# Order of the first transfers, flags and weight tiles, and six more unread products, in a macaron block on one core

### Which function is being tuned?

```python
def ffn(x, gate_w, up_w, down_w, gate_s, up_s, down_s):   # INTER = 704
    g = jnp.einsum('th,ih->ti', xf, gate_w) * gate_s
    u = jnp.einsum('th,ih->ti', xf, up_w) * up_s
    hdn = jax.nn.silu(g) * u
    return jnp.einsum('ti,hi->th', hdn, down_w) * down_s

x = x + 0.5 * ffn(layernorm(x), ...)
x = x + attention(layernorm(x), Wq, Wk, Wv, Wo)
x = x + 0.5 * ffn(layernorm(x), ...)
```

### Which lines change?

Only the orders change, in the first 25 us. SyncE issues the weights in the order rg0, rg1, rg2, rg3, rd0, rd1, with gs and us behind them, and the later transfers in another order. VectorE looks at the flags in the same order, and takes the first low part (`xl.f1.0.0`) after five flags and the second after `flags`. TensorE does one more `warm` ahead of the first transposes and one more behind them; the tiles `ga.1.0.0` and `ua.1.0.0` stand ahead of the flag's product; `g` and `u` are ended in another order, and four more `warm` stand behind them. In the rest of TensorE's order the pieces and their sequence are the same and only the numbers of banks 1 to 5 are exchanged, which makes up the length of the diff (left out but for one line of it; the last `warm`, much later, is renumbered from 13 to 19).

```diff
-warm.0@0 warm.1@0 warm.2@0 warm.3@0 warm.4@0 warm.5@0 warm.6@0 warm.7@0 warm.8@0 warm.9@0 warm.10@0 xT.f1.0.0@0 xT.f1.0.1@1 warm.11@2 flag@2 warm.12@3
-ga.1.0.1@3 ga.1.0.0@4 branch g.1.0.0 ua.1.0.0@5 g.1.0.1 u.1.0.0 ua.1.0.1@6 u.1.0.1 g.1.0.2@7 u.1.0.2@0 g.1.0.3@2 u.1.0.3@1 g.1.0.4@4 xT.f1.1.0@3
...
-st.3.1.3.1@01 st.3.1.5.1@64 warm.13@3h s.5.3.0.0@32 st.3.1.3.0@16 s.5.4.1.a@54 s.5.5.1.a@30 st.3.1.4.1@12 s.5.5.0.1@46 pv.3.1.1 st.3.1.6.a@02
...
+warm.0@0 warm.1@0 warm.2@0 warm.3@0 warm.4@0 warm.5@0 warm.6@0 warm.7@0 warm.8@0 warm.9@0 warm.10@0 warm.11@0 xT.f1.0.0@0 xT.f1.0.1@1 warm.12@7
+warm.13@7 warm.14@7 ga.1.0.0@2 ua.1.0.0@3 flag@4 ga.1.0.1@5 ua.1.0.1@6 branch g.1.0.0 u.1.0.0 g.1.0.1 u.1.0.1 warm.15@7 warm.16@7 warm.17@7 warm.18@7
+g.1.0.2@7 u.1.0.2@0 g.1.0.3@1 u.1.0.3@4 g.1.0.4@2 xT.f1.1.0@5 xT.f1.1.1@3 u.1.0.4@6 u.1.0.5@7 g.1.1.0@0 u.1.1.0@1 g.1.1.1@4 u.1.1.1@5 dn.1.0.0.0@2
...
+s.4.5.1.a@20 st.3.1.5.0@14 st.3.1.7.a@56 s.5.3.0.1@31 st.3.1.3.1@04 st.3.1.5.1@62 warm.19@5h s.5.3.0.0@51 st.3.1.3.0@46 s.5.4.1.a@32 s.5.5.1.a@50
...
-bn.f1.0.3 bn.f1.0.0 bn.f1.0.2 bn.f1.0.1 va.f1.0 flag.0 flag.2 flag.1 flag.4 flag.5 flag.3 flags xl.f1.0.0 flagint xl.f1.0.1 bn.f1.1.2 bn.f1.1.1
+bn.f1.0.0 bn.f1.0.1 bn.f1.0.2 bn.f1.0.3 va.f1.0 flag.0 flag.1 flag.2 flag.3 flag.4 xl.f1.0.0 flag.5 flags xl.f1.0.1 flagint bn.f1.1.2 bn.f1.1.1
...
-x00 x02 us rg0 rg2 rg1 rd0 rd1 rg3 wc0 gs x1 wc1 ds wc2 x2 wc3 x5 wc4 x3 rq wc5 md ro sin x4 mk sp x6 cos x7 on0 zw.0.0.0 on1 zw.0.0.1 ld00.0.0
+x00 x02 rg0 rg1 rg2 rg3 rd0 rd1 gs us wc0 ds wc1 x1 wc2 x2 wc3 rq wc4 ro wc5 x3 mk md x5 sin x4 sp x6 cos x7 on0 zw.0.0.0 on1 zw.0.0.1 ld00.0.0
```

More of the change, by code:

```diff
@@ L210 @@
[L210 to L237, removed]
@@ L242 @@
[L242 to L249, removed]
@@ L250 @@
-st.6.0.0.0@32 s.7.7.0.0@17 pv.5.1.2 st.6.0.1.0@04 st.6.0.1.1@37 s.7.6.0.1@25 qk.3.0.0.0@1 st.5.1.6.a@43 s.7.7.1.0@20 pv.6.0.0@7 st.6.1.1.0@54
-s.7.7.0.1@13 st.6.0.3.a@02 pv.5.1.3 s.7.6.1.0@51 st.6.0.2.a@40 s.7.6.1.1@36 s.7.7.1.1@21 st.6.1.0.0@05 qk.3.0.0.1@4 st.6.1.1.1@61 st.6.1.0.1@53
-s.8.6.1.0@20 pv.6.0.1 s.8.6.1.1@64 s.8.4.1.a@50 st.6.1.2.1@12 st.6.1.3.0@74 s.8.7.1.0@35 st.6.1.2.0@16 st.6.1.3.1@07 s.8.6.0.0@23 s.8.6.0.1@65
-pv.6.1.0@1 st.6.1.5.0@27 s.8.4.0.0@35 st.6.1.4.0@46 pv.6.1.1 s.8.4.0.1@07 st.7.0.0.1@36 st.7.0.0.0@54 qk.3.0.1.0@2 st.6.1.5.1@06 st.6.1.4.1@73
@@ L254 @@
-s.8.1.0.a@54 qk.3.0.1.1@0 st.6.1.7.a@27 st.6.1.6.a@65 s.8.2.0.0@34 pv.6.1.2 s.8.7.0.1@27 st.7.0.3.a@05 s.8.2.0.1@36 pv.6.1.3 st.7.0.1.1@45
-s.8.3.0.0@70 st.7.0.1.0@63 s.8.7.1.1@12 st.7.0.2.a@45 s.8.7.0.0@06 st.7.1.0.0@37 s.8.5.0.0@41 pv.7.0.0@5 st.7.1.1.1@07 st.7.1.1.0@16 s.8.5.0.1@32
-pv.7.0.1 s.9.0.0.a@47 st.7.1.2.0@12 s.9.2.0.0@03 st.7.1.0.1@57 s.8.0.0.a@64 s.8.3.0.1@10 st.7.1.3.0@73 s.9.4.0.0@42 st.7.1.2.1@65 pv.7.1.0@1
-st.7.1.4.1@72 s.9.4.0.1@36 st.7.1.3.1@05 s.9.2.0.1@42 s.8.5.1.a@37 st.7.1.4.0@60 st.7.1.5.0@45 pv.7.1.1 st.7.1.5.1@74 s.9.1.0.a@35 s.9.4.1.a@20
@@ L266 @@
-st.9.1.7.a@74 s.10.7.1.1@25 s.10.6.1.0@30 s.10.6.1.1@14 o.1.6@7 o.1.7 st.9.1.5.1@52 st.9.1.2.1@34 qk.3.1.1.1@0 st.9.1.5.0@14 s.11.5.0.0@72
-s.11.2.0.0@35 pv.9.1.1 st.10.0.0.1@14 s.11.4.0.0@02 st.9.1.6.a@37 pv.9.1.2 s.11.4.1.a@40 st.10.0.1.0@15 s.11.5.1.a@32 st.10.0.0.0@74 s.11.6.1.1@50
-pv.9.1.3 s.11.2.0.1@24 st.10.0.2.a@37 s.11.3.0.1@51 s.11.5.0.1@06 v.3.1.0@2 v.3.1.1 st.10.0.1.1@13 s.11.0.0.a@67 s.12.1.0.a@05 s.11.6.0.1@14
-st.10.0.3.a@36 v.3.1.2@2 v.3.1.3 s.11.4.0.1@75 s.11.3.0.0@61 s.11.1.0.a@40 st.10.1.0.1@23 pv.10.0.0@7 st.10.1.0.0@12 s.12.3.0.0@63 st.10.1.1.1@45
@@ L274 @@
-st.11.0.2.a@14 s.12.7.1.1@37 s.12.5.0.1@50 st.11.1.0.0@46 pv.11.0.0@1 s.12.7.0.1@74 st.11.1.1.1@36 pv.11.0.1 s.12.6.0.0@25 st.11.1.1.0@06
-s.13.1.0.a@43 st.11.1.2.0@71 s.13.3.0.0@20 st.11.1.2.1@56 pv.11.1.0@7 st.11.1.4.1@41 s.12.2.0.1@56 st.11.1.4.0@32 s.13.3.0.1@04 st.11.1.3.0@51
-s.13.4.0.1@62 st.11.1.7.a@43 st.11.1.3.1@50 s.13.4.1.a@16 st.11.1.5.0@35 s.13.0.0.a@24 st.11.1.5.1@06 s.13.2.0.1@31 s.13.2.0.0@52 s.13.6.0.0@46
-pv.11.1.1 st.11.1.6.a@03 s.13.6.0.1@14 s.13.6.1.0@56 s.13.4.0.0@23 st.12.0.0.0@50 pv.11.1.2 st.12.0.1.0@63 st.12.0.1.1@02 s.13.5.0.0@54 pv.11.1.3
@@ L278 @@
-st.12.0.0.1@16 s.13.7.0.0@32 s.13.5.1.a@40 st.12.0.3.a@57 st.12.1.0.0@31 st.12.0.2.a@60 s.13.7.0.1@75 s.13.5.0.1@41 st.12.1.0.1@23 pv.12.0.0@7
-st.12.1.1.0@13 s.13.7.1.1@56 st.12.1.1.1@04 s.14.2.0.0@21 pv.12.0.1 st.12.1.2.1@63 s.13.6.1.1@05 st.12.1.2.0@41 s.13.7.1.0@27 pv.12.1.0@3
-st.12.1.4.0@67 st.12.1.4.1@51 s.14.2.0.1@04 o.2.0@2 o.2.1 st.12.1.3.0@65 st.12.1.3.1@41 s.14.1.0.a@07 o.2.2@2 s.14.3.0.1@56 s.14.3.0.0@71
-st.12.1.7.a@04 pv.12.1.1 st.12.1.6.a@60 st.12.1.5.1@54 s.14.0.0.a@71 o.2.3 st.12.1.5.0@61 s.14.6.0.0@07 st.13.0.0.0@45 s.14.4.0.0@26 xT.f2.0.1@1
@@ L286 @@
-st.13.1.6.a@40 s.15.0.0.a@27 o.2.5 st.14.0.0.1@60 st.14.0.0.0@75 s.15.3.0.0@24 pv.13.1.2 st.14.0.1.0@54 st.14.0.1.1@70 s.15.3.0.1@26 pv.13.1.3
-st.14.0.3.a@34 s.15.1.0.a@52 st.14.0.2.a@70 s.15.4.0.0@63 o.2.6@4 o.2.7 st.14.1.0.0@57 s.15.6.0.0@20 st.14.1.0.1@16 pv.14.0.0@3 st.14.1.1.0@51
-s.15.4.0.1@06 st.14.1.1.1@27 pv.14.0.1 st.14.1.2.0@41 s.15.6.0.1@02 s.15.5.0.0@67 pv.14.1.0@5 st.14.1.4.0@71 s.15.5.0.1@04 st.14.1.3.0@32
-s.15.5.1.a@67 st.14.1.4.1@41 s.15.6.1.1@02 st.14.1.3.1@37 s.15.4.1.a@16 st.14.1.2.1@40 s.15.6.1.0@32 st.14.1.7.a@76 s.15.7.1.0@14 s.15.7.0.0@20
@@ L302 @@
-dn.2.6.1.0@0 dn.2.6.1.1 dn.2.6.0.0@7 dn.2.6.0.1 g.2.7.2@1 u.2.7.2@4 g.2.7.3@3 u.2.7.3@6 g.2.7.4@5 u.2.7.4@2 u.2.7.5@0 da.2.7.0.0@7 da.2.7.0.1@1
-da.2.7.1.0@4 dn.2.7.0.0 dn.2.7.0.1 dn.2.7.1.0 da.2.7.1.1@3 dn.2.7.1.1
+warm.0@0 warm.1@0 warm.2@0 warm.3@0 warm.4@0 warm.5@0 warm.6@0 warm.7@0 warm.8@0 warm.9@0 warm.10@0 warm.11@0 xT.f1.0.0@0 xT.f1.0.1@1 warm.12@7
+warm.13@7 warm.14@7 ga.1.0.0@2 ua.1.0.0@3 flag@4 ga.1.0.1@5 ua.1.0.1@6 branch g.1.0.0 u.1.0.0 g.1.0.1 u.1.0.1 warm.15@7 warm.16@7 warm.17@7 warm.18@7
@@ new lines @@
+g.1.0.2@7 u.1.0.2@0 g.1.0.3@1 u.1.0.3@4 g.1.0.4@2 xT.f1.1.0@5 xT.f1.1.1@3 u.1.0.4@6 u.1.0.5@7 g.1.1.0@0 u.1.1.0@1 g.1.1.1@4 u.1.1.1@5 dn.1.0.0.0@2
+dn.1.0.0.1 dn.1.0.1.0@3 xT.f1.2.0@6 dn.1.0.1.1 xT.f1.2.1@7 g.1.1.2@0 u.1.1.2@1 g.1.1.3@2 u.1.1.3@4 g.1.1.4@5 u.1.1.4@3 u.1.1.5@0 xT.f1.3.1@1 g.1.2.0@7
+xT.f1.3.0@2 u.1.2.0@4 u.1.2.1@6 g.1.2.1@5 dn.1.1.0.0@3 dn.1.1.0.1 dn.1.1.1.0@0 dn.1.1.1.1 g.1.2.2@7 u.1.2.2@1 xT.a.0.1@4 g.1.2.3@5 u.1.2.3@6 g.1.2.4@0
+xT.a.0.0@2 u.1.2.4@7 u.1.2.5@1 qk.0.0.0.0@5 g.1.3.0@6 qk.0.0.0.1@4 g.1.3.1@0 u.1.3.1@2 dn.1.2.0.0@7 dn.1.2.0.1 dn.1.2.1.0@3 dn.1.2.1.1 u.1.3.0@1
@@ new lines @@
+xT.f1.4.1@4 g.1.3.3@5 u.1.3.3@0 qk.0.0.1.0@2 xT.f1.4.0@6 g.1.3.2@4 u.1.3.5@5 u.1.3.2@1 qk.0.0.1.1@0 v.0.0.2@2 g.1.3.4@4 u.1.3.4@1 xT.f1.5.1@7 v.0.0.3
+xT.f1.5.0@0 v.0.0.0@4 g.1.4.1@6 g.1.4.0@5 v.0.0.1 u.1.4.0@1 u.1.4.1@3 dn.1.3.1.0@6 xT.a.1.1@5 dn.1.3.0.0@3 xT.a.1.0@1 dn.1.3.1.1 dn.1.3.0.1
+qk.0.1.0.0@4 qk.0.1.0.1@5 g.1.4.2@0 g.1.4.3@1 v.0.1.0@6 u.1.4.2@7 u.1.4.3@4 v.0.1.2@5 v.0.1.1 g.1.4.4@1 u.1.4.5@0 u.1.4.4@7 qk.0.1.1.0@4 v.0.1.3
+qk.0.1.1.1@2 xT.f1.6.0@3 s.0.2.0.1@61 s.0.3.0.1@70 s.0.3.0.0@54 g.1.5.0@6 u.1.5.1@1 g.1.5.1@2 u.1.5.0@6 dn.1.4.1.0@4 dn.1.4.0.0@2 xT.f1.6.1@6
@@ new lines @@
+dn.1.4.1.1 dn.1.4.0.1 g.1.5.2@1 u.1.5.2@5 g.1.5.3@7 u.1.5.3@3 u.1.5.4@4 g.1.5.4@2 u.1.5.5@1 xT.f1.7.1@5 s.0.0.0.a@67 s.0.1.0.a@30 s.0.2.0.0@24
+g.1.6.0@7 xT.f1.7.0@1 g.1.6.1@6 u.1.6.0@3 u.1.6.1@7 dn.1.5.0.0@0 dn.1.5.0.1 s.1.2.0.1@42 s.1.1.0.a@63 s.1.2.0.0@57 s.1.3.0.1@10 dn.1.5.1.0@2
+xT.a.2.0@6 dn.1.5.1.1 g.1.6.3@5 xT.a.2.1@1 u.1.6.3@4 g.1.6.2@3 u.1.6.2@6 s.0.6.0.1@20 s.0.7.0.1@51 s.1.3.0.0@43 u.1.6.5@7 g.1.6.4@6 u.1.6.4@4
+s.0.7.1.1@10 s.0.6.1.1@56 g.1.7.1@7 g.1.7.0@4 u.1.7.1@3 s.1.0.0.a@17 s.0.7.0.0@25 s.0.7.1.0@46 u.1.7.0@0 dn.1.6.1.0@7 dn.1.6.0.0@6 dn.1.6.0.1
@@ new lines @@
+s.0.5.0.1@21 s.0.6.0.0@40 s.0.5.1.a@35 dn.1.6.1.1 g.1.7.3@6 g.1.7.2@0 u.1.7.3@4 u.1.7.2@2 s.0.4.0.0@73 s.0.4.0.1@10 s.0.4.1.a@56 u.1.7.5@4 g.1.7.4@2
+u.1.7.4@7 s.0.5.0.0@03 s.0.6.1.0@12 qk.1.0.0.0@4 qk.1.0.0.1@7 dn.1.7.0.0@3 dn.1.7.0.1 dn.1.7.1.0@4 dn.1.7.1.1 s.1.4.0.1@07 s.1.5.1.a@21 s.1.4.1.a@63
+s.1.5.0.0@54 st.0.0.1.1@76 st.0.0.3.a@30 st.0.0.1.0@72 s.1.6.0.0@63 s.1.6.1.1@50 st.0.0.0.1@42 qk.1.0.1.0@7 st.0.0.0.0@10 st.0.0.2.a@26 s.1.6.0.1@43
+qk.1.0.1.1@5 st.0.1.0.0@01 st.0.1.0.1@72 s.1.7.1.0@36 pv.0.0.0@4 s.1.4.0.0@75 st.0.1.1.0@12 s.1.6.1.0@60 pv.0.0.1 st.0.1.1.1@37 s.1.7.1.1@25
@@ new lines @@
+st.0.1.3.1@10 s.1.7.0.1@46 v.1.0.0@7 v.1.0.1 st.0.1.3.0@51 s.1.7.0.0@36 st.0.1.2.0@04 s.1.5.0.1@27 pv.0.1.0@5 st.0.1.5.0@60 st.0.1.4.0@71 s.2.1.0.a@42
+v.1.0.2@3 st.0.1.5.1@07 s.2.2.0.1@21 v.1.0.3 st.0.1.2.1@47 s.2.2.0.0@26 xT.a.3.0@0 st.0.1.4.1@13 s.2.0.0.a@72 s.2.3.0.1@46 pv.0.1.1 st.0.1.6.a@37
+st.0.1.7.a@14 s.2.3.0.0@62 xT.a.3.1@0 st.1.0.0.0@71 s.2.4.0.0@46 pv.0.1.2 s.2.5.0.0@23 st.1.0.0.1@47 st.1.0.1.1@61 qk.1.1.0.0@0 st.1.0.1.0@43
+st.1.0.3.a@72 s.2.6.0.0@16 pv.0.1.3 s.2.4.0.1@42 s.2.5.0.1@03 st.1.0.2.a@71 pv.1.0.0@5 st.1.1.1.1@63 st.1.1.1.0@74 s.2.6.0.1@12 pv.1.0.1 s.2.6.1.0@06
@@ new lines @@
+s.2.4.1.a@41 s.2.5.1.a@72 st.1.1.2.0@56 st.1.1.2.1@34 qk.1.1.0.1@1 st.1.1.0.1@62 st.1.1.0.0@37 s.3.1.0.a@40 v.1.1.0@5 v.1.1.1 s.2.7.0.0@31
```

(19 more changed lines are left out.)

89 lines of the change are left out of this document (56 added, 33 removed).

### What did one profiled run look like?

One profiled execution on the slowest core, in us unless ns is written; L12 is line 12 of the kernel. 1 busy time (PEld: TensorE's weight loads), 2 busy tenths in 40 slices (PEclk: granted clock), 3 DMA queues, 4 the chain that ended last, 5 costly groups with the idle time before them and its releaser, 6 DMA issues.

```text
span 776.7 us, 16757 instructions
## 1 busy us (share of the span) xinstructions
PE 756.5 (97%) x6046; PEld 515.7 (66%) x6046; DVE 616.7 (79%) x1267; ACT 549.2 (71%) x1066; POOL 391.0 (50%) x430
## 2 busy tenths in 40 slices
...
GB/s 325 367 1 43 94 220 106 19 44 120 104 166 154 218 165 140 78 128 185 134 180 184 70 85 203 171 91 83 126 138 121 58 31 51 48 15 1 1 85 108
DMA packets 61406, 90.51 MB, mean 117 GB/s; under 512 B 19900, under 2 KB 24380, under 8 KB 61068
## 3 DMA queue, kind: packets, MB, share of 16 engines
...
...
## 4 chain that ended last, share of the span: by engine, by line
PE 93%; ACT 2%; DVE 2%; DMA 1%; issue 1%; SPq 0%; POOL 0%; DVEq 0%
PE psum L1152 20%; PE psum L1263 18%; PE psum L1103 13%; PE psum L1246 13%; PE psum L1221 12%; PE psum L1181 11%; PE psum L1121 3%; PE psum L1231 2%; ACT PT L1379 2%; DMA RD<-wd 1%; DVE NP L1515 1%; POOL HL_f L1575 0%; ACT HH_f L1342 0%; DVE SH L1515 0%; ACT OS L1387 0%
## 5 line engine op out<-in xcount | busy, mean ns | idle before, releaser
L1379 ACT ACTIVATE PT<-psum 128x512 f32<-128x512 f32 (+2 forms) x640 | 310.0, 567 | 89.2 <-PE psum L1246 88.0
L1515 DVE TENSOR_REDUCE NP<-psum 128x1 f32<-128x512 f32 (+3 forms) x448 | 264.0, 642 | 16.2 <-PE psum L1221 9.1
L1632 POOL TENSOR_SCALAR_AFFINE_SELECT PT<-PT 128x512 f32<-128x512 f32 x128 | 80.3, 640 | 189.9 <-ACT PT L1379 189.6
L1263 PE MATMUL psum<-PT,V 128*32 128x512 f32 (+3 forms) x1536 | 144.6, 496 | 0.0
L1221 PE MATMUL psum<-K,Q 56*128 56x256 f32 (+3 forms) x768 | 136.8, 394 | 3.5 <-ACT PT L1379 2.7
L1575 POOL TENSOR_TENSOR HL_f<-HF_f,HH_f 128x512 fp32r<-128x512 f32 x80 | 102.8, 1294 | 73.5 <-ACT HH_f L1342 73.4
L1246 PE MATMUL psum<-Q,K 58*128 58x512 f32 (+2 forms) x768 | 136.6, 403 | 2.1 <-DVE NP L1515 0.9
L1152 PE MATMUL psum<-XH,WG_f 128*128 128x512 f32 x344 | 137.6, 400 | 0.0
L1152 PE MATMUL psum<-XL,WG_f 128*128 128x512 f32 x344 | 135.1, 393 | 0.0
L1453 DVE SCALAR_TENSOR_TENSOR HF_f<-psum,US,G_f 128x512 f32<-128x512 f32 (+1 forms) x90 | 66.9, 749 | 71.5 <-ACT G_f L1327 29.2
L1515 DVE TENSOR_REDUCE SH<-psum 128x1 f32<-128x512 f32 (+3 forms) x192 | 105.8, 591 | 11.6 <-PE psum L1231 10.7
...
## 6 DMA issues: line engine op xcount, KB each, us to landing
...
```

Of the source, the lines that this page charges most:

```text
L1263: ins = tn.matmul(bank(*piece)[32 * h:32 * h + 32, skip:512], V[b % 2][:, col:col + 32], pt_view(gr, c2, j)[:, h, :], start=(j == 0), stop ...
L1379: sc.activation(dst, src, ACT.Exp, scale=0.25).then_inc(S["act_exp"], 1)
L1515: ve.tensor_reduce(out=acc, in_=src, axis=AX, op=ALU.max, negate=True).then_inc(S["dve_max"], 1)
L1632: gp_.affine_select(out=pt, in_=pt, compare_op=ALU.is_ge, fill=0.0, base=0, pattern=[[0, 4], [1, P]], channel_multiplier=-1).then_inc(S["p ...
```

### How fast was the old version?

| | us |
|---|---|
| median of 3 runs | 776.96 |
| lowest, highest | 774.87, 777.96 |
| the profiled execution | 778.54 |
| its span | 776.7 |
| TensorE busy | 756.5 (97%) |
| VectorE busy | 616.7 (79%) |
| ScalarE busy | 549.2 (71%) |
| GpSimd busy | 391.0 (50%) |

### Faster or slower?

About level: a run takes 0.38% less time than it did.

The changed kernel takes 774.67 us (median of 12 runs, 772.35 to 776.48) against 777.63 us before (12 runs, 774.87 to 779.22). The ratio is 0.9962, with a 95% interval of 0.9947 to 0.9977: faster by 0.38%. The profiled execution took 776.48 us with a span of 774.4 us, 2.3 us less than the span of before.

The account below looks back on a forecast made before the run. TensorE was taken to bound the kernel (busy 97% of the span). Terms -0.8 - 2.0 + 1.7 gave -1.1 us with the clock held, otherwise about 0 or +1.5 us; forecast 776.6 us, range 774.7 to 778.6.

Parts of the forecast that it names:

- The clock: First tiles: if the fuller pause brings the clock back sooner, ten products save 0.20 us each, 2.0 us.
- the cases: First tiles: -1.1 us if the clock holds, about 0 if back after some products, +1.5 us if no sooner.
- The case in which the clock held: Up to the steady stream: 0.8 us earlier start and 2.0 us saved, against 1.7 us added, giving -1.1 us.
- The four unread products behind the first tiles: On TensorE's path ahead of the steady stream: a cost of 4 x 0.42 = 1.7 us at full rate.
- the same sum: Up to TensorE's steady stream: -0.8 - 2.0 + 1.7 = -1.1 us if the clock holds.
- The earlier start: First two tiles: no wait for the flags, only for their weights' copy; a start 0 to 0.8 us earlier.
- The other side: Clock low through four products (2.9 us), VectorE's statistics and second block's transposes late: about 781 us; chance of slower 0.04.

### Why was the prediction wrong?

**The main cause.** The change makes the kernel faster because TensorE runs the first tiles of the first block at full clock instead of at half. In the profile before, the clock is at 0.50 from 11.7 to 18.5 us, a product of these tiles takes 0.43 us, and the second block's steady stream of products begins at 25.69 us. In the profile after, the clock is at 1.00 there, a product takes 0.23 us, and the second block's stream begins at 23.47 us. With unread products alone added to the kernel before and no order changed, it began at 23.74 us. With every new order but only six unread products ahead of the first transposes, TensorE ran at half rate until 15.4 us and the stream began at 25.08 us. The twelve executions of the changed kernel average 6.6 us at half clock, 69 of the kernel before 13.7 us. A line fitted to the executions of all kernels gives 0.35 us of span for each microsecond at half clock (153 executions of the two kernels and six variants), so these 7.1 us make 2.5 us; the means of the times differ by 2.3 us (776.75 and 774.50), and by 2.9 us if the twelve executions of before that ran beside the changed kernel are taken. At equal clock the two kernels are the same within 0.3 us.

**Where the change acts.** It was said that only the first 25 us matter and that TensorE bounds them. The spans differ by 2.3 us and the second block's stream by 2.2 us: right for the profiled pair. It did not see that the clock also falls later in some executions and not in others. The eight traces (one of each of the two kernels and of six variants, which behind 25 us differ in bank numbers alone) show stretches at 0.50 near 184, 294, 505 and 530 us, at most two in one trace and none in one of them; from the second block's stream to the end they took 746.4 us with none and 751.8 us with 13.7 us of them. The 7.1 us at half clock by which the averages differ are close to the 6.8 us of the one stretch over the first tiles, so the later ones need not differ between the two kernels; that is an argument, as only one execution of each has a trace.

**The clock.** The prediction left it open whether the clock would hold, took 2.0 us for it if it did, and set the forecast of 776.6 us between the cases. It held. The size was right: with unread products alone added to the kernel before, the second block's stream came 1.95 us earlier. The case in which the clock held was given as -1.1 us, which would be 775.9 us, and 774.67 us lies below that too: with its whole weight on this case the forecast would still have been too high.

**The four unread products behind the first tiles.** This is the step that failed. They were charged 1.7 us, at 0.42 us each, an average over the eleven products at the kernel's start (4.63 us) that was taken as the full rate. Nine of those eleven ran at half rate: in the trace of the kernel before, the two instructions (halves) of each start 0.21 us apart until 8.2 us and 0.11 us apart after it, though the granted clock is shown as 1.00 throughout. Behind the first tiles the same product took 0.22 us (0.89 us for four). And even that is hardly paid. Without the four the kernel took 774.50 us, and the second block's stream began at 23.53 us instead of 23.47 us, as TensorE then waits for the second block's input, whose transfer lands at 15.69 us and whose rows leave ScalarE at 22.22 us. In the changed kernel these rows come 0.26 us sooner, so that the four cost about 0.2 us there by estimate. With 0 in place of 1.7 us the same sum gives -2.8 us from 776.96 us, or 774.2 us, 0.5 us from the median. With 0.3 us for the earlier start as well (next paragraph) it gives -2.3 us, which is the difference of the two profiled spans. The stated range, 774.7 to 778.6 us, ended 0.03 us above the measured time. That the time lies so near its edge says little: the interval of the ratio allows a gain of 1.8 to 4.1 us.

**The earlier start.** It was put at 0 to 0.8 us, by the wait for the weights' copy. In the chain the first tiles began at 12.84 us for 14.82 us: 1.98 us. The transposes came 0.8 us earlier, since VectorE now begins with the half of the block that lands first (3.95 us for 4.76 us), which the prediction did not count. But little of the early start is worth anything, for the same reason as above: the kernel before with seven unread products more, and no order changed, took 775.12 us (ratio 0.9975, 0.9963 to 0.9988) and reached the second block's stream at 23.74 us, 0.27 us behind the changed kernel. The reordering is thus worth about 0.3 us while the clock is up; with the new orders and none of the added products the second block's stream began at 23.45 us in a trace with the clock up. That it is off the path behind 20 us was said of the later transfers and held; that the first block ends in a wait for the second was not seen.

**The other side.** The warning was of a clock that stays low through the four products and of late statistics. Neither came. With all new orders but half of the products ahead of the transposes, TensorE was at half rate until 15.4 us, the second block's stream began at 25.08 us and the kernel took 776.35 us, ratio 1.0005 (0.9984 to 1.0025): a start at half rate undoes the gain, and the time ends where it was before.

**What the products and what the orders do.** Both go with more time at full clock. Seven unread products added to the old orders brought 0.25% (8.4 us at half clock on average), the new orders alone 0.22% (774.91 us, ratio 0.9978, 0.9958 to 0.9998; 8.5 us), the change 0.38% (6.6 us), against 13.7 us in the kernel before. How the orders act on the clock is not shown. The first tile starts earlier with them (13.06 us in that trace, 14.48 us before), but TensorE does not idle less: 1.85 and 1.78 us ahead of the transposes and of the first tile, where the kernel before has 1.98 us and 1.48 us. What is not settled either is the share of each: the changed kernel without its three early products took 776.12 us (0.9992, 0.9978 to 1.0005), which is slower than the orders alone though it has four products more, and its one trace shows the clock up and the stream at 18.10 us. With twelve executions that fall on different clocks, 1.2 us between two such kernels may be scatter.

The Trainium skill, page "TensorE: Matmul & The Clock Gate", section "Part 1: The HAM clock gate", has it that half rate is the default and that activity releases it. The traces agree: unread products took 0.45 us at the start and 0.22 us behind the first tiles. The same section says that the point of the transition differs between runs of one kernel. No kernel here has two traces; in six kernels that begin with the same eleven products, their halves go from 0.21 to 0.11 us apart at points from 6.9 to 9.8 us.
